# Expert blocks of 128 rows, and each expert's weights split once into a slot chosen by a register

## What was changed

Blocks are 128 rows, one tile each, and 39 are always run. Every expert's weights are loaded and split once, in the order of the experts, into one of two slots of one large tile: expert e goes to slot (e+1) mod 2. Expert 0 is split by ScalarE and VectorE as before; experts 1 to 7 by GpSimd, both parts, with the raw weights of experts 2 to 7 fetched by GpSimd's own queue. Before it overwrites a slot GpSimd reads a register with the number of the last block of the expert two before, and waits until that many down products are done. TensorE reads the expert of each tile into a register, computes the slot from it, waits for that expert's split, and addresses the weights of each matmul through that register.

```diff
-BLK = 256
+BLK = 128
 NBLK = (2 * B * T + E * (BLK - 1)) // BLK
...
-        BT = BLK // P
-        NU = NBLK * BT
+        NU = NBLK
         AHEAD, XRING, CHUNKS, OF_UP = 2, 4, 6, 4
+        GU, DN = DC * 2 * HF, HTC * D
         h = s["h"]
 
         taken.close()
-        weights = lambda z, p: [[z.sb(f"{n}_{part}{p}", [P, DC, w], F32R) for part in ("hi", "lo")]
-                                for n, w in (("Wgu", 2 * HF), ("Wd", D))]
-        W1 = weights(m, 1)
+        y = [m.sb(f"y{p}", [P, D]) for p in two]
         xT = [[m.sb(f"xT_{part}{i}", [P, DC, P], F32R) for part in ("hi", "lo")] for i in range(XRING)]
-        y = [m.sb(f"y{p}", [P, BT, D]) for p in two]
-        W = (weights(m, 0), W1)
-        raw = [m.sb(f"raw{k}", [P, 2 * HF]) for k in range(CHUNKS)]
+        W = m.sb("W", [P, 2, 2 * (GU + DN)], F32R)
...
+        LO = (0, GU), (2 * GU, 2 * GU + DN)
+
+        def parts_of(e, k):
+
+            at = LO[0][0] + k * 2 * HF if k < OF_UP else LO[1][0] + (k - OF_UP) * 2 * HF
+            low_at = at + (GU if k < OF_UP else DN)
+            slot = (e + 1) % 2
+            return W[:, slot, at:at + 2 * HF], W[:, slot, low_at:low_at + 2 * HF]
+
+        def rows_of(e, k):
+
+            return wgu[e, :, k, :] if k < OF_UP else wd[e, :, 2 * (k - OF_UP):2 * (k - OF_UP) + 2, :]
...
-            def load_weights(n):
-                e = nc.sync.value_load(expert_of[0:1, n:n + 1], min_val=0, max_val=E - 1) if n else 0
+            def load_weights(e):
                 for k in range(CHUNKS):
-                    if n:
-                        sp.wait_ge(w_lo, CHUNKS * (n - 1) + k + 1)
-                    if k < OF_UP:
-                        dst, w = raw[k][:, :], wgu[bass.ds(e, 1), k].rearrange("o p n -> p (o n)")
-                    else:
-                        dst = raw[k][:, :].rearrange("p (t n) -> p t n", t=2)
-                        w = wd[bass.ds(e, 1), k - OF_UP].rearrange("o p t n -> p (o t) n")
-                    sp.dma_start(dst, w).then_inc(raw_in[k], 16)
+                    if e:
+                        sp.wait_ge(w_lo, k + 1)
+                    sp.dma_start(whole_chunk(k), rows_of(e, k)).then_inc(raw_in[k], 16)
...
+            load_weights(1)
+            for n in range(NU):
+                if n + 2 < NU:
...
+            def split(e):
+                for k in range(CHUNKS):
+                    if e == 1:
+                        pool.wait_ge(raw_in[k], 32)
+                    elif k in (0, OF_UP):
+                        pool.wait_ge(dn_in if k else gu_in, 16 * (e - 1))
+                    hi, lo = parts_of(e, k)
+                    nc.gpsimd.tensor_copy(hi, raw[:, k, :]).then_inc(w_hi, 1)
+                    pool.wait_ge(w_hi, CHUNKS * e + k + 1)
+                    nc.gpsimd.tensor_tensor(lo, raw[:, k, :], hi.bitcast(F32), ALU.subtract).then_inc(w_lo, 1)
+                    if k == OF_UP - 1 and e + 1 < E:
+                        pool.wait_ge(w_lo, CHUNKS * e + OF_UP)
+                        pool.dma_start(raw[:, 0:OF_UP, :], wgu[e + 1]).then_inc(gu_in, 16)
+                    if k == CHUNKS - 1 and e + 1 < E:
+                        pool.wait_ge(w_lo, CHUNKS * (e + 1))
+                        pool.dma_start(raw[:, OF_UP:CHUNKS, :].rearrange("p k (t n) -> p (k t) n", t=2), wd[e + 1]
+                                       ).then_inc(dn_in, 16)
+
+            pool.wait_ge(scattered, 16 * 2 * NT)
+            pool.wait_ge(mod_done, 3)
+            pool.wait_ge(w_lo, CHUNKS)
+            split(1)
...
+            pool.wait_ge(ends_ready, 1)
+            for e in range(2, E):
+
+                free_at = nc.gpsimd.value_load(end_of[0:1, e - 2:e - 1], min_val=1, max_val=NU)
+                pool.wait_ge(out_done, free_at)
+                nc.gpsimd.tensor_tensor(spare[:, :], ident[:, 0:1], ident[:, 0:1], ALU.mult).then_inc(slot_free, 1)
+                pool.wait_ge(slot_free, e - 1)
+                split(e)
...
+            def expert_now(u):
+
+                if u == 0:
+                    return 0
+                if u == 1:
+                    pe.wait_ge(experts_ready, 1)
+                return nc.tensor.value_load(expert_of[0:1, u:u + 1], min_val=0, max_val=E - 1)
...
-            def product(out, lhs, rhs, at, done):
+            def product(out, lhs, slot, first, low, step, done):
                 for c in range(DC):
                     for i, j in passes:
-                        last = nc.tensor.matmul(out[:, :], lhs[i][:, c, :], rhs[j][:, c, at], start=(c + i + j == 0),
+                        at = first + j * low + c * step
+                        rhs = W[:, bass.ds(slot, 1), at:at + 512].rearrange("p o n -> p (o n)")
+                        last = nc.tensor.matmul(out[:, :], lhs[i][:, c, :], rhs, start=(c + i + j == 0),
                                                 stop=(c == DC - 1 and j == 1))
                 last.then_inc(done, 1)
 
-            def gate(u):
-                n, t = divmod(u, BT)
-                if t == 0:
-                    pe.wait_ge(w_lo, CHUNKS * n + OF_UP)
+            def gate(u, e, slot):
+                pe.wait_ge(w_lo, e * CHUNKS + OF_UP)
                 pe.wait_ge(x_lo, u + 1)
                 if u == 1:
                     pe.wait_ge(mod_taken, 4)
                 if u >= 2:
                     pe.wait_ge(gel_ready, u - 1)
-                product(ps_gate[u % 2], xT[u % XRING], W[n % 2][0], slice(0, HF), gate_done)
-
-            def up(u):
-                n = u // BT
+                product(ps_gate[u % 2], xT[u % XRING], slot, LO[0][0], GU, 2 * HF, gate_done)
...
+            slot_of = lambda e: 1 if isinstance(e, int) else nc.tensor.snap((e + 1) % 2)
+            now = {}
             for u in range(AHEAD):
                 turn_rows(u)
             for u in range(NU):
-                gate(u)
+                e = expert_now(u)
+                now[u] = e, slot_of(e)
+                gate(u, *now[u])
...
-            def high_weights(n, k):
-                act.wait_ge(raw_in[k], 16 * (n + 1))
-                if n >= 2:
-                    act.wait_ge(up_done if k < OF_UP else out_done, BT * (n - 1))
-                w, at = half(n, k)
-                nc.scalar.copy(w[0][:, at, :].rearrange("p c n -> p (c n)"), raw[k][:, :]).then_inc(w_hi, 1)
+            def high_weights(k):
+                act.wait_ge(raw_in[k], 16)
+                nc.scalar.copy(parts_of(0, k)[0], raw[:, k, :]).then_inc(w_hi, 1)
...
-                n, t = divmod(u, BT)
                 act.wait_ge(out_done, u + 1)
-                if n >= 2 and t == 0:
-                    act.wait_ge(y_stored[n % 2], 16 * (n // 2))
-                nc.scalar.copy(y[n % 2][:, t, :], ps_out[u % 2][:, :]).then_inc(y_ready, 1)
-                if t == BT - 1:
-                    act.wait_ge(y_ready, u + 1)
-                    act.dma_start(yg[n], y[n % 2][:, :, :]).then_inc(y_stored[n % 2], 16)
+                if u >= 2:
+                    act.wait_ge(y_stored[u % 2], 16 * (u // 2))
+                nc.scalar.copy(y[u % 2][:, :], ps_out[u % 2][:, :]).then_inc(y_ready, 1)
+                act.wait_ge(y_ready, u + 1)
+                act.dma_start(yg[u], y[u % 2][:, :]).then_inc(y_stored[u % 2], 16)
...
+            V.tensor_copy(end_of[:, :], end[k][:, :]).then_inc(ends_ready, 1)
...
-            def low_weights(n, k):
-                dve.wait_ge(w_hi, CHUNKS * n + k + 1)
-                w, at = half(n, k)
-                V.tensor_tensor(w[1][:, at, :].rearrange("p c n -> p (c n)"), raw[k][:, :],
-                                w[0][:, at, :].rearrange("p c n -> p (c n)").bitcast(F32), ALU.subtract).then_inc(w_lo, 1)
+            def low_weights(k):
+                dve.wait_ge(w_hi, k + 1)
+                hi, lo = parts_of(0, k)
+                V.tensor_tensor(lo, raw[:, k, :], hi.bitcast(F32), ALU.subtract).then_inc(w_lo, 1)
...
```

More of the change, by code:

```diff
@@ L1681, in expert_mixture @@
         HTC = HF // P
-        BT = BLK // P
-        NU = NBLK * BT
+        NU = NBLK
         AHEAD, XRING, CHUNKS, OF_UP = 2, 4, 6, 4
+        GU, DN = DC * 2 * HF, HTC * D
         h = s["h"]
         taken.close()
-        weights = lambda z, p: [[z.sb(f"{n}_{part}{p}", [P, DC, w], F32R) for part in ("hi", "lo")]
-                                for n, w in (("Wgu", 2 * HF), ("Wd", D))]
-        W1 = weights(m, 1)
+        y = [m.sb(f"y{p}", [P, D]) for p in two]
         xT = [[m.sb(f"xT_{part}{i}", [P, DC, P], F32R) for part in ("hi", "lo")] for i in range(XRING)]
-        y = [m.sb(f"y{p}", [P, BT, D]) for p in two]
-        W = (weights(m, 0), W1)
-        raw = [m.sb(f"raw{k}", [P, 2 * HF]) for k in range(CHUNKS)]
+        W = m.sb("W", [P, 2, 2 * (GU + DN)], F32R)
+        raw = m.sb("raw", [P, CHUNKS, 2 * HF])
         pes = m.sb("pes", [P, E])
-        ident = m.sb("ident", [P, P])
+        ident, spare = m.sb("ident", [P, P]), m.sb("spare", [P, 1])
         ms, std, r0, r1, tot = (m.sb(n, [P, NT]) for n in ("ms", "std", "r0", "r1", "tot"))
@@ L1706, in expert_mixture @@
```

(95 more changed lines are left out.)

## The computation

```python
# x: (4, 512, 512), E = 8, TOP_K = 2, H = F = 512
probs = softmax(logits32)
_, choices = approx_max_k(logits32, k=2)
xs_order = choices.ravel().argsort()
sorted_xs = x_flat[repeat(arange(2048), 2)[xs_order], :]          # 4096 rows, sorted by expert
gate_out = ragged_dot(sorted_xs, w_gate, group_sizes=tokens_per_expert)     # 512 -> 2 x 512
activation = gelu(gate_out[:, 0, :]) * gate_out[:, 1, :]
expert_outputs = ragged_dot(activation, linear, group_sizes=tokens_per_expert)  # 512 -> 512
out = einsum('blkd,blk->bld', expert_outputs in token order, combine_weights)
```

## The kernel as it stood

| | |
|---|---|
| time, median of 3 runs | 2693.8 us (2691.03 to 2695.26) |
| span of the profiled execution | 2686.2 us |
| TensorE busy over the span | 2410.6 us (90%) |
| VectorE, ScalarE, GpSimd busy | 1766.4, 1280.2, 1099.5 us (66%, 48%, 41%) |
| mean granted TensorE clock | 0.956 |
| expert stage, first gate matmul to the end of the stage's matmuls | about 1226 to 1656 us |

### Its profile

The page is one execution under the profiler, slowest core; times in us unless marked ns, Lnnn a source line. Parts: engine busy times, 40 slices in busy tenths (PEclk is TensorE's granted clock), DMA queues, the critical chain, the costliest instruction groups (busy, mean ns, idle before and its releaser), DMA issues. The chain is left out here.

```text
span 2686.2 us, 34535 instructions
## 1 busy us (share of the span) xinstructions
PE 2410.6 (90%) x10120; PEld 1635.8 (61%) x10120; DVE 1766.4 (66%) x2613; ACT 1280.2 (48%) x2550; POOL 1099.5 (41%) x1112
## 2 busy tenths in 40 slices
PE   7999979999999996989999996469898876999999
PEld 5788845555555554766888884345454424788877
DVE  4230239999999996686555553569999996511253
ACT  3323039999999995335555552643223213411121
POOL 0112035666666663673000002249999994111110
PEclk9999989999999997989999998789999998999999
DMA  5254435555555544768677773644544456101021
GB/s 181 84 137 169 119 101 165 167 168 167 174 160 165 172 153 150 234 207 279 228 228 227 233 223 114 222 134 174 181 159 172 171 181 175 65 24 47 14 89 63
DMA packets 287526, 421.45 MB, mean 157 GB/s; under 512 B 37816, under 2 KB 120776, under 8 KB 287408
## 3 DMA queue, kind: packets, MB, share of 16 engines
q1 hardware_dynamic: 252656, 369.16, 43.6%
q10 hardware_dynamic: 28704, 33.08, 3.6%
q0 software_dynamic: 6048, 17.75, 2.0%
HBM read 304.11 MB, written 115.82 MB: 156 GB/s over the span
## 5 line engine op out<-in xcount | busy, mean ns | idle before, releaser
L1068 ACT ACTIVATE attn_probs<-attn_ps_score,attn_nmax 128x512 f32<-128x512 f32 x512 | 342.8, 674 | 2.4 <-DVE attn_nmax L1142 2.4
L2670 PE MATMUL scan_ps_o<-scan_qs,scan_sel 128*128 128x512 f32 x512 | 278.6, 635 | 66.0 <-DVE scan_qs L2611 58.8
L2628 DVE TENSOR_TENSOR_SCAN scan_st<-scan_ps_dec,scan_kv 128x512 f32<-128x512 f32 x256 | 305.5, 1208 | 11.5 <-POOL scan_kv L2577 11.5
L975 PE MATMUL attn_ps_score<-attn_KK,attn_X 64*128 64x512 f32 x512 | 214.1, 464 | 20.8 <-ACT attn_probs L1068 20.4
L2206 POOL DMA_INDIRECT gla_vb<-rows_y,row_i x32 | 32.6, 1020 | 469.6 <-POOLq L3327 412.5
L1156 DVE SCALAR_TENSOR_TENSOR attn_mixed<-attn_probs,attn_cf,attn_mixed 128x512 f32<-128x512 f32 x256 | 193.3, 755 | 9.1
L2670 PEld LDWEIGHTS scan_ps_o<-scan_qs,scan_sel 128*128 128x128 f32 x512 | 90.5, 195 | 167.9 <-DVE scan_qs L2611 105.8
L2577 POOL TENSOR_TENSOR scan_kv<-gla_vb,gla_gk 128x512 f32<-128x512 f32 x128 | 161.1, 1287 | 38.6 <-POOLq L2098 32.4
L1131 DVE TENSOR_REDUCE attn_raw<-attn_ps_score 128x2 f32<-128x1024 f32 x128 | 156.4, 1222 | 27.3 <-PE attn_ps_score L975 26.1
L975 PE MATMUL attn_ps_score<-attn_KL,attn_X 64*128 64x512 f32 x512 | 172.5, 421 | 0.0
L975 PE MATMUL attn_ps_score<-attn_KK,attn_Y 64*128 64x512 f32 x512 | 160.0, 397 | 1.1 <-POOL attn_Y L865 1.1
(11 more groups left out here) (559 smaller groups left out, 6779.9 us busy)
## 6 DMA issues: line engine op xcount, KB each, us to landing
gla_vb<-gv SPq DMA_DIRECT2D x256, 256.0 KB
moe_raw<-in_L_ffn_gating SPq DMA_DIRECT2D x92, 512.0 KB, 4.4
rows_x<-attn_zeros SPq DMA_DIRECT2D x32, 1024.0 KB, 13.4
moe_raw<-in_L_ffn_linear SPq DMA_DIRECT2D x46, 512.0 KB, 4.6
late<-rows SPq DMA_DIRECT2D x32, 384.0 KB, 9.2
attn_spread<-rows SPq DMA_DIRECT2D x32, 384.0 KB, 9.0
moe_xb<-rows_x SPq DMA_DIRECT2D x23, 512.0 KB, 4.8
rows_y<-moe_y ACTq DMA_DIRECT2D x23, 512.0 KB, 6.5
```

Of the source, the lines that this page charges most:

```text
L975: last = nc.tensor.matmul(ps_score[n][:, j, :], weights, y[p][half, :], start=(r == 0), stop=(r == len(terms) - 1))
L1068: nc.scalar.activation(probs[b][:, at_j, :], ps_score[n][:, j, :], ACT.Exp, bias=nmax[b][:, at_j:at_j + 1], accum_out=Z[b][:, at_j:at_j + ...
L2628: V.tensor_tensor_scan(st[r][:, :], ps_dec[n % 2][:, :], kv[r][:, :], 0.0, ALU.mult, ALU.add).then_inc(st_ready, 1)
L2670: nc.tensor.matmul(ps_o[w][:, :], sel[:, P - GPH - GPH * d:2 * P - GPH - GPH * d], qs[i % RING][:, :], start=(d == 0), stop=(d == HALF - 1 ...
```

## Forecast, written ahead of the run

The prediction took the expert stage to be bound by TensorE. From 2693.8 us it took 64 for seven tiles fewer, added 19 for register reads and 3 for short experts, giving about 2651 us, range 2625 to 2692.

## Measured

Change in run time: -2.4%.

| | before | after |
|---|---|---|
| time, median | 2692.4 us (2689.4 to 2695.3) | 2629.9 us (2629.3 to 2631.7) |
| span of the profiled execution | 2686.2 us | 2630.0 us |
| TensorE busy over the span | 2410.6 us | 2358.6 us |
| VectorE, ScalarE, GpSimd busy | 1766.4, 1280.2, 1099.5 us | 1607.9, 1139.5, 1252.3 us |
| first to last gate matmul | 1226.2 to 1642.7 us | 1236.2 to 1586.6 us |

The ratio of the times is 0.9763, with a 95% interval of 0.975 to 0.9776: 62.5 us less. The stage is 66.1 us shorter between its first and last gate matmul (416.5 and 350.4 us), more than the two profiled spans differ.

The account below looks back on a forecast made before the run.

Parts of the forecast that it names:

- The direction: Whole kernel: the change makes it faster, chance 0.85; within 0.2% 0.04, slower 0.11.
- the bound: Expert stage: bound by TensorE, busy for all of each 100 us from 1300 to 1600 us at clock 1.00.
- where the gain comes from: Expert stage: 39 tiles of 128 rows instead of 46, seven fewer at about 9.2 us of TensorE, 64 us less.
- the register read: TensorE reads the expert from SBUF once per tile: 0.5 us for each of 38 tiles, 19 us added.
- The work taken from VectorE, ScalarE and the queues: Expert stage: splits leaving ScalarE and VectorE and weight loads saved lie off the path, worth nothing by themselves.
- The register instructions for the addresses: TensorE's register-addressed matmuls: register instructions of some 37 and 29 ns should fit beside one matmul in 208 ns.
- The way to a slower kernel that the forecast feared: Register work of 36 matmuls a tile doesn't hide: 60 ns each, 84 us, about 2735 us; slower had chance 0.11.
- GpSimd's pace: GpSimd's splits of seven experts: at most 30 us each against 37 to 46 us per expert, just keeping up.
- 3 us for short experts: Expert stage: 3 us added in case experts with few tiles leave GpSimd's split too little time.

## Afterwards

### Why the prediction was right, and which terms were mis-sized

The forecast was faster, 2651 us with a range of 2625 to 2692 us; the kernel took 2629.9 us where the one before takes 2692.4 us. The direction, the bound and where the gain comes from held. The sum was 22 us too high: its terms, 2693.8 - 64 + 19 + 3, add up to 2651.8 us. One term, the register read, was charged 19 us and cost nothing.

**The main cause.** The expert stage is bound by TensorE, 100% busy at a granted clock of 1.00 in the stretches from 1300 to 1500 us before and after, and it runs 39 tiles of 128 rows where it ran 46. The forecast said 7 tiles of 9.2 us, 64 us. The traces give 9.20 us a tile before and 9.16 us after, so 7 x 9.20 = 64.4 us, and 38 x 0.04 = 1.5 us from the slightly shorter tile; the stage shrank by 66.1 us between its first and last gate matmul. The time shrank by 62.5 us.

**The work taken from VectorE, ScalarE and the queues is worth nothing by itself.** So the forecast had it, and a kernel with the weights loaded and split once but blocks of 256 rows shows it: 2693.0 us, ratio 1.0001 to the kernel before (0.9988 to 1.0013), although VectorE was down from 58 to 23 us in 100 and the queues from 0.71 to 0.36.

**But it is what makes the seven tiles worth something.** The forecast counted this relief as nothing and did not ask what small blocks would do without it. All four combinations were run. The two below on the left are one run each, and the kernel before took 2691.9 us beside the 2698.4 us.

| | weights per block | weights once per expert |
|---|---|---|
| blocks of 256 rows, 46 tiles | 2692.4 us | 2693.0 us |
| blocks of 128 rows, 39 tiles | 2698.4 us (rows issued ahead of the weights; 2850.6 us in the old order) | 2629.9 us |

With small blocks and weights per block, 3 MB are loaded for every tile: the queues moved 335 GB/s at 0.94 to 0.95 busy, VectorE was at 80%, and between 1240 and 1640 us TensorE waited 36 times for a split, 60.8 us in all. A tile took 11.2 us, and 39 of those are somewhat longer than 46 of 9.2 (437 and 423 us). ScalarE waited for the load of a gate or up weight for only 1.6 us in that time. As the trace reads, what sets the pace there is the order of work: the splits for the next tile stand on ScalarE and VectorE behind work that needs this tile's gate product, a circle of 11.0 us. In the old order of SyncE's queue the rows came behind the weights as well, TensorE waited for them 32 times between 1235 and 1720 us, 117.1 us in all, its clock fell to 0.81 of full speed in one stretch, and a tile took 15.0 us. Neither half of the change gained as it was run; together they gain 62.5 us. That is the cause of the result as the runs show it. Open is whether small blocks alone would gain with another order of the splits.

**The term that failed: the register read.** The forecast charged 0.5 us for each of 38 tiles, 19 us, for reading the expert into a register on TensorE. The read takes what was assumed (302 and 151 ns; put one behind the other the reads start 0.64 us apart), but it costs nothing: a tile with one read takes 9.16 us, where one without took 9.20 us. TensorE's sequencer issues ahead of the array: the read for the tile whose first matmul starts at 1383.68 us began at 1380.5 us and was over by 1381.1 us, while the previous down product still ran. The Trainium skill, Advanced Engine Details and Errata, section Sequencer and Instruction Queues, has engine instructions pushed into a queue and control instructions executed in the sequencer's microcode; by that rule matmuls already queued go on during a read, and the trace agrees, with TensorE at 100% in the stretch from 1300 to 1500 us. The lead is some 3.2 us, of which the one read uses about 1.1 us. With four more reads a tile the kernel took 2658.1 us, 28 us or 0.74 us a tile more, and with eight more 2823.2 us, 193 us or 5.1 us a tile more: with the eight the array stood still for about 3 us before each tile, and its clock fell to 0.86 of full speed. The register instructions for the addresses, 24 a tile of 46 ns, hid as forecast. The way to a slower kernel that the forecast feared, 60 ns on each matmul because this register work does not hide, did not come about: matmuls start 484 times in 100 us instead of 480.

**The other term: GpSimd's pace.** The forecast put a split at up to 30 us and said that GpSimd just keeps up, with 3 us for short experts. The split takes about 23 us, because the copy is 1.04 us and not as long as the 2.39 us subtraction. No short expert came up while it mattered: GpSimd's slots become free 36.6 us apart once and 45.7 us apart four times, four and five tiles. It waited six times for TensorE, 118.1 us in all, 13.2 to 22.4 us at a time, and TensorE never waited for it. The 3 us were not spent.

The two terms, 19 + 3 us, are the whole error of 22 us. Two small ones cancel: the sum started from 2693.8 us, 1.4 us above the median of all four runs, 2692.4 us, and its 64 us were 1.5 us more than the time shrank.

### What to carry to other kernels

Where a stage is full on one engine, count that engine's work units and price the saving there; but then ask of every other engine and queue whether it can feed the shorter unit, because sides that were 55 to 71% busy with work per block set the pace when blocks become half as large, here through the order in which the engines wait for one another. Two halves of a change can be worth the whole gain together while each alone, as here, is worth nothing or less. A register read on an engine whose sequencer runs ahead is free as long as it fits in that lead, here some 3 us, and is paid beyond it, so measure the lead before adding more reads.

### What the runs showed of the hardware that was not expected

- The cost of register reads on TensorE rises steeply once they no longer fit in the sequencer's lead: one a tile costs nothing, five cost 0.74 us and nine cost 5.1 us. In the last case TensorE had been idle for 2.9 us before the product, and its next matmuls started 0.43 us apart where they had been 0.23 us apart, the lower of its two clock levels, 1.2 and 2.4 GHz. The Trainium skill, TensorE: Matmul & The Clock Gate, section Wait — 56ns, not 53.3ns?, states 426.7 and 215.7 ns from start to start for 512 columns at these two levels; the first agrees with the trace, and the matmuls at the upper level here are some 5% slower than the second (12 in 2.73 us, 0.228 us each).
- GpSimd copies 128x1024 float32 into float32r in 1.04 us, as fast as ScalarE's cast of the same size (1.06 us), while its subtraction of that size takes 2.39 us against VectorE's 1.24 us.
- With blocks of 128 rows, weights per block and the rows issued first, the queues of this core carried 335 GB/s at 0.95 busy, against 229 GB/s at 0.72 in the kernel before, and ScalarE still waited for the loads of gate and up weights for only 1.6 us in 400.
